# Four chained convolution and inverse layers: a new order of VectorE's and GpSimd's work, shorter root corrections, split load signals

### What is the reference?

```python
def _gn(v, G=8, eps=1e-05):
    g = v.reshape(B_, G, C_ // G, H_, W_)
    m = jnp.mean(g, axis=(2, 3, 4), keepdims=True)
    s = jnp.var(g, axis=(2, 3, 4), keepdims=True)
    return ((g - m) / jnp.sqrt(s + eps)).reshape(v.shape)

x = x + _L0_conv_ref(_gn(x), w0, b0)   # A: 3x3 convolution, zero padding
x = x + _L1_conv_ref(_gn(x), 5)        # B: inverse of every 128x128 image, 5 Newton-Schulz steps
x = x + _L2_conv_ref(_gn(x), w2)       # C: 3x3 convolution, circular (by FFT in the reference)
x = x + _L3_conv_ref(_gn(x), K)        # D: 3x3 convolution, last row and column zero

# B: absW = abs(W); scale = max column sum * max row sum
#    X = swapaxes(W, -1, -2) / scale
#    5 times: X = X @ (2 I - W @ X)
```

### What does the change do?

VectorE's list is dealt anew: A's statistics, weights and low parts move behind steps of B's first round, and D's weights and first low part ahead of its second round. In the last cycle D's statistics start in the first round. The stationary matrices of C and D are made in the prologue. Root corrections become three operations that give half the inverse root (the tap mask is doubled for it); for B two operations of that kind and an addition, at another place. Row statistics of B and C get buffers and PSUM regions of their own. GpSimd does z + z2 before U. C's first two window loads signal a semaphore each. TensorE's and ScalarE's lists follow.

```diff
-            tap[(row == r + dy), dy, r] = 1.0
+            tap[(row == r + dy), dy, r] = 2.0
...
+            sp.dma_start(cC.win[:, k0:k0 + regular, :], windows(OUT_ROWS * k0, regular))\
+                .then_inc(s_first_C[g] if g < 2 else cC.s_win, 16)
...
+        def half_rsqrt(dve, link, inv, ve, sd, t):
+            link(dve.reciprocal(t, sd))
+            link(dve.scalar_tensor_tensor(t, ve, t, sd, ALU.mult, ALU.add))
+            link(dve.reciprocal(inv, t))
...
+            if c is cC and g < 2:
+                act.wait_ge(s_first_C[g], at(16, b, 16))
...
         def act_norms(act, b, prev, nxt):
...
+            if isinstance(b, int) and b == 1:
+                high_parts(act, cC, 0, 0)
+                high_parts(act, cC, 0, 1)
...
         def dve_rows_B_end(dve, link, b):
-            row_stats_4(dve, link, sB_sd, tB, b)
-            link(dve.tensor_tensor(tB[:, 4, :], tB[:, 2, :], tB[:, 1, :], ALU.mult))
+            dve.wait_ge(sB_sd, at(1, b, 1))
+            link(dve.reciprocal(tB[:, 5, :], tB[:, 3, :]))
+            link(dve.tensor_tensor(tB[:, 1, :], tB[:, 2, :], tB[:, 5, :], ALU.mult))
+            link(dve.tensor_tensor(tB[:, 4, :], tB[:, 1, :], tB[:, 3, :], ALU.add))
...
         def dve_cycle(dve, i, prev, nxt, nxt2):
+            middle = prev and nxt
             dve_norms(dve, i, prev, nxt)
-            if nxt and prev:
+            if middle:
+                win_stats_1(dve, cA, i + 1, 2, 3)
+            dve_step(dve, i, 0, 0, 0)
+            if middle:
+                win_stats_2(dve, cA, i + 1)
+            dve_step(dve, i, 0, 0, 1)
+            if middle:
                 win_stats_3(dve, cA, i + 1)
-                win_weights(dve, cA, i + 1)
-                low_parts(dve, cA, i + 1, 0)
-                low_parts(dve, cA, i + 1, 1)
-            dve_step(dve, i, 0, 0, 0)
-            dve_step(dve, i, 0, 0, 1)
-            if nxt and prev:
-                low_parts(dve, cA, i + 1, 2)
-            if not prev:
-                for c in (cC, cD):
-                    for dy in range(TAPS):
-                        stationary(dve, c, dy)
+            if not nxt:
+                win_stats_1(dve, cD, i - 1, 0)
...
+            if middle:
+                low_parts(dve, cA, i + 1, 0)
+                dve_step(dve, i, 0, 3, 0)
+                dve_step(dve, i, 0, 3, 1)
+                for g in range(1, NG):
+                    low_parts(dve, cA, i + 1, g)
...
         def pool_powers(pool, b, r):
...
+            y_y2(0)
+            y_y2(1)
+            y_y2_z(0)
+            z_z2(0)
+            z_z2(1)
+            y_y2_z(1)
             pool_add(pool, b, 2 * r)
             pool_add(pool, b, 2 * r + 1)
...
             first_convs(dve)
+            for c in (cC, cD):
+                for dy in range(TAPS):
+                    stationary(dve, c, dy)
             dve.wait_ge(s_x1, 16 * n_x1)
             row_stats_1(dve, x1, st, sB_bn, 0, G)
```

More of the change, by code:

```diff
@@ L208, in build @@
         s_xsp1, s_xpool1 = sem("x_1_loaded_by_sp"), sem("x_1_loaded_by_pool")
+        s_first_C = [sem(f"win_C_group_{g}_loaded") for g in range(2)]
         s_x1d = sem("x1_rows_in_dram")
@@ L254, in build @@
         n_xs = NCHK + 2
-        n_x2 = NG + 1
+        n_x2 = NG - 1
         n_x3 = 5
@@ L302, in store_x2 @@
             if ch == 0:
-                wait(sp, cC.s_win, at(16 * n_x2, b))
+                wait(sp, cC.s_dl, at(NG, b))
             sp.wait_ge(s_x2, at(NCHK, b, ch + 1))
@@ L437, in win_stats_1 @@
                     dve.wait_ge(c.s_win, at(16 * n, turn, 16 * n))
-                for j in (range(3), range(3, 6), range(6, last))[part]:
+                for j in (range(3), range(3, 6), range(6, last), ())[part]:
                     if tail:
@@ L537, in high_parts @@
                     wait(act, cD.s_acc, at(NG, b - 2))
-                if c is cC:
-                    act.wait_ge(c.s_win, at(16 * n_x2, b, 16 * n_x2))
+            if c is cC and g < 2:
+                act.wait_ge(s_first_C[g], at(16, b, 16))
+            if c is cC and g == 2:
+                act.wait_ge(c.s_win, at(16 * n_x2, b, 16 * n_x2))
             act.activation(c.d[:, 0, k0:k0 + kn, 1:W + 1], c.win[:, k0:k0 + kn, :], ACT.Identity,
@@ L578, in row_stats_2, with row_sums, row_stats_3, row_var @@
             dve.tensor_tensor(sq, sq, halves[:, :, 2], ALU.add).then_inc(s_bn, 1)
-        def row_stats_3(dve, link, s_sum, s_ve, t, b):
-            dve.wait_ge(s_sum, at(2, b, 2))
-            link(dve.tensor_reduce(t[:, 4, :], row_ps[:, 2 * G:4 * G].rearrange("p (g a) -> p g a", a=2),
+        def row_sums(st):
+            return row_ps[:, 0:4 * G] if st is not st_C else win_ps[:, 320:320 + 4 * G]
+        def row_stats_3(dve, link, b):
+            dve.wait_ge(sB_sum, at(2, b, 2))
+            link(dve.tensor_reduce(tB[:, 4, :], row_sums(st)[:, 2 * G:4 * G].rearrange("p (g a) -> p g a", a=2),
                                    AX.X, ALU.add))
[L585 to L590, removed]
+            dve.tensor_scalar(tB[:, 2, :], tB[:, 4, :], EPS, None, ALU.add).then_inc(sB_ve, 1)
         def row_mean(pe, st, s_bn, s_sum, b):
             pe.wait_ge(s_bn, at(2, b, 1))
-            pe.matmul(row_ps[:, 0:2 * G], ones_mean[:, :],
+            pe.matmul(row_sums(st)[:, 0:2 * G], ones_mean[:, :],
                       st[:, :, :].rearrange("p g (a t) -> p (g a) t", t=3)[:, :, 1],
                       start=True, stop=True).then_inc(s_sum, 1)
-        def row_var(pe, s_bn, s_sum, b):
+        def row_var(pe, st, dev, s_bn, s_sum, b):
             pe.wait_ge(s_bn, at(2, b, 2))
-            pe.matmul(row_ps[:, 2 * G:4 * G], ones_var[:, :], dev[:, 1, :], start=True, stop=True)\
+            pe.matmul(row_sums(st)[:, 2 * G:4 * G], ones_var[:, :], dev[:, 1, :], start=True, stop=True)\
                 .then_inc(s_sum, 1)
@@ L735, in pe_norms @@
             for g in range(NG):
[L736 to L739, removed]
                 if prev:
@@ L787, in pe_cycle @@
             pe_square(pe, i, 0)
-            for k in range(1, POWERS):
-                pe_power(pe, i, 0, k)
+            if prev and nxt:
+                win_mean(pe, cA, i + 1)
+            pe_power(pe, i, 0, 1)
+            pe_power(pe, i, 0, 2)
+            if prev and nxt:
+                win_var(pe, cA, i + 1)
+            pe_power(pe, i, 0, 3)
             for j in range(1, APPLIED):
@@ L796, in pe_cycle @@
                     conv_group(pe, cA, i + 1, g, (cC, i - 1))
-                if prev and nxt and g == 2:
+                if prev and nxt and g == 3:
                     win_mean(pe, cD, i - 1)
@@ L802, in pe_cycle @@
             pe_square(pe, i, 1)
[L803 to L816, removed]
+            if not nxt:
+                win_mean(pe, cD, i - 1)
+            pe_power(pe, i, 1, 1)
+            pe_power(pe, i, 1, 2)
+            if not nxt:
+                win_var(pe, cD, i - 1)
+            pe_power(pe, i, 1, 3)
+            pe_apply(pe, i, 1, 1)
+            if prev and nxt:
+                conv_group(pe, cD, i - 1, 0, beside)
+            pe_apply(pe, i, 1, 2)
+            pe_apply(pe, i, 1, 3)
+            for g in range(1 if nxt else 0, NG):
                 if prev:
                     conv_group(pe, cD, i - 1, g, beside)
-                if nxt and g == 1:
-                    row_var(pe, sB_bn, sB_sum, i + 1)
-                if g == 2:
+                if nxt and g == 2:
+                    row_mean(pe, st, sB_bn, sB_sum, i + 1)
+                if nxt and g == 2 and not prev:
+                    row_var(pe, st, dev, sB_bn, sB_sum, i + 1)
+                if g == (3 if nxt else 2):
                     row_mean(pe, st_C, sC_bn, sC_sum, i)
-                if g == 3:
-                    row_var(pe, sC_bn, sC_sum, i)
+                if nxt and g == 4 and prev:
+                    row_var(pe, st, dev, sB_bn, sB_sum, i + 1)
+                if g == (4 if nxt else 3):
+                    row_var(pe, st_C, dev_C, sC_bn, sC_sum, i)
         def pe_end(pe):
@@ L849, in act_norms @@
                     conv_out(act, cC, b - 1, g)
[L850 to L853, removed]
         def act_step(act, b, r, k, s):
@@ L895, in act_cycle @@
                     act_U(act, i, 1)
-            if nxt and prev:
-                for g in range(3, NG):
+                if prev and nxt and k == 2:
+                    win_sqrt(act, cA, i + 1)
+            if prev and nxt:
+                for g in range(NG):
                     high_parts(act, cA, i + 1, g)
@@ L901, in act_cycle @@
             act_U(act, i, 3)
-            for g in range(NG):
-                if nxt and prev:
+            if prev and nxt:
+                for g in range(NG):
                     conv_out(act, cA, i + 1, g)
[L905 to L908, removed]
+                    if g == 4:
+                        high_parts(act, cD, i - 1, 0)
+                    if g == 5:
+                        high_parts(act, cD, i - 1, 1)
+                        win_sqrt(act, cD, i - 1)
```

(149 more changed lines are left out.)

63 lines of the change are left out of this document (24 added, 39 removed).

### What does the profiler show before the change?

The page is one execution under the profiler, slowest core; times in us unless marked ns, Lnnn a source line. Parts: engine busy times, 40 slices in busy tenths (PEclk is TensorE's granted clock), DMA queues, the critical chain, the costliest instruction groups (busy, mean ns, idle before and its releaser), DMA issues.

```text
span 713.8 us, 12749 instructions
## 1 busy us (share of the span) xinstructions
PE 605.0 (85%) x3880; PEld 509.4 (71%) x3880; DVE 538.2 (75%) x1550; ACT 342.6 (48%) x681; POOL 242.5 (34%) x315
## 2 busy tenths in 40 slices
PE   0685687799889999999989998999999998977656
PEld 0455686598769787789769886879768876966444
DVE  3765877869978897979887897889797777396560
ACT  0344522574457446555358336645555545622332
POOL 5020622162513550193216351265016231550202
PEclk9998898999999999999999999999999999987888
DMA  5250044055144424344314424442423332300432
GB/s 152 60 157 20 1 121 140 0 125 165 52 129 106 142 75 132 87 114 144 110 54 118 146 79 114 108 139 84 126 71 86 119 101 71 81 31 30 128 93 59
DMA packets 85859, 69.07 MB, mean 97 GB/s; under 512 B 7886, under 2 KB 77166, under 8 KB 84910
## 3 DMA queue, kind: packets, MB, share of 16 engines
q1 hardware_dynamic: 82366, 63.98, 31.5%
q0 software_dynamic: 3456, 4.63, 2.5%
HBM read 31.84 MB, written 25.30 MB: 80 GB/s over the span
## 4 chain that ended last, share of the span: by engine, by line
PE 30%; issue 29%; DVE 17%; POOL 12%; DMA 4%; ACT 3%; SPq 3%; POOLq 0%; DVEq 0%; ACTq 0%
PE conv_ps L624 19%; PE V_ps L754 6%; PE R_ps L754 4%; POOL RX L1186 3%; POOL RC L1181 2%; POOL U L1174 2%; POOL d_C L656 2%; DMA x<-x_dram 1%; POOL RC L1190 1%; DVE st L562 1%; DVE d_A L512 1%; SPq L272 1%; DVE d_C L512 1%; POOL win_A L272 1%; DVE sums L953 1%
## 5 line engine op out<-in xcount | busy, mean ns | idle before, releaser
L624 PE MATMUL conv_ps<-d_C,w_C 128*96 128x512 f32 (+1 forms) x486 | 116.8, 391 | 24.0 <-POOL d_C L656 15.8
L624 PEld LDWEIGHTS conv_ps<-d_C,w_C 128*96 128x96 f32 x486 | 74.8, 166 | 55.0 <-issue 13.9
L1181 POOL TENSOR_TENSOR RC<-RY 128x512 f32<-128x512 f32 x32 | 41.7, 1323 | 208.1 <-ACT RY L858 208.1
L624 PE MATMUL conv_ps<-d_A,w_D 128*96 128x512 f32 (+1 forms) x432 | 103.0, 388 | 4.4 <-DVE w_D L505 3.9
L656 POOL TENSOR_TENSOR d_C<-d_C,ones_all 128x8 fp32r<-128x8 f32 (+1 forms) x96 | 25.9, 307 | 195.9 <-DVE d_C L512 195.9
L624 PE MATMUL conv_ps<-d_A,w_A 128*96 128x512 f32 (+1 forms) x378 | 88.2, 388 | 4.0 <-DVE d_A L512 4.0
L624 PEld LDWEIGHTS conv_ps<-d_A,w_D 128*96 128x96 f32 x432 | 66.2, 165 | 28.3 <-DVE w_D L505 4.0
L624 PEld LDWEIGHTS conv_ps<-d_A,w_A 128*96 128x96 f32 x378 | 59.1, 166 | 25.9 <-DVE w_A L505 4.0
L645 ACT ACTIVATE out_D<-conv_ps,col_D 96x508 f32<-96x508 f32 (+1 forms) x48 | 31.0, 646 | 89.9 <-PE conv_ps L624 89.5
L1011 DVE TENSOR_TENSOR VT<-V_ps,V 128x512 f32<-128x512 f32 x64 | 42.7, 683 | 39.9 <-PE V_ps L754 39.7
L858 ACT ACTIVATE RY<-R_ps 128x512 f32<-128x512 f32 x64 | 37.8, 590 | 56.0 <-PE R_ps L754 55.9
(11 more groups left out here) (189 smaller groups left out, 1215.5 us busy)
## 6 DMA issues: line engine op xcount, KB each, us to landing
win_C<-rows_dram SPq DMA_DIRECT2D x40, 256.0 KB, 4.0
x<-x_dram SPq DMA_DIRECT2D x16, 512.0 KB, 4.3
rows_dram<-x SPq DMA_DIRECT2D x32, 256.0 KB
y<-out_D SPq DMA_DIRECT2D x160, 48.0 KB
win_D<-out_C SPq DMA_DIRECT2D x7, 1056.0 KB, 6.8
x_dram<-out_A SPq DMA_DIRECT2D x35, 192.0 KB, 2.1
win_A<-x SPq DMA_DIRECT2D x84, 64.0 KB
win_A<-x POOLq DMA_DIRECT2D x56, 64.0 KB, 2.7
```

Of the source, the lines that this page charges most:

```text
L624: ins = pe.matmul(conv_ps[g % 2][0:OP, 0:kn, :], c.w[:, wp, dx * OP:(dx + 1) * OP], c.d[:, dp, k0:k0 + kn, dx:dx + W], start=n == 0, stop= ...
L1181: pool.tensor_tensor(RC[s][:, :, :], RY[s][:, :, :], RY2[s][:, :, :], ALU.add).then_inc(s_half, 1)
```

### What were the times without the change?

| | before |
|---|---|
| device time, median of 3 (us) | 718.91 (718.31 to 720.0) |
| the profiled execution's own time, its span (us) | 715.86, 713.8 |
| TensorE matmul, busy | 605.0 us, 85% |
| VectorE, busy | 538.2 us, 75% |
| ScalarE, busy | 342.6 us, 48% |
| GpSimd, busy | 242.5 us, 34% |
| mean granted TensorE clock | 0.962 |

### What was predicted before the run?

TensorE was taken to bound the middle, chains through VectorE the first and last batches. Gains of 6 + 4 + 11 + 6 + 2 = 29 us, less some 4 us for collisions, gave 694 us, range 680 to 708 us.

### Did it help?

Change in run time: -4.8%.

| | before | after |
|---|---|---|
| device time, median of 4 (us) | 719.33 (718.31 to 720.0) | 685.13 (682.25 to 685.61) |
| the profiled execution's own time, its span (us) | 715.86, 713.8 | 685.61, 683.8 |
| TensorE matmul, busy | 605.0 us, 85% | 598.3 us, 87% |
| VectorE, busy | 538.2 us, 75% | 530.6 us, 78% |
| GpSimd, busy | 242.5 us, 34% | 231.5 us, 34% |

The ratio is 0.9517 (95% interval 0.9488 to 0.9547): 34.2 us faster. The two profiled executions differ by 30.0 us, since that of before ran 3.5 us under its median.

The account below looks back on a forecast made before the run.

Parts of the forecast that it names:

- Stationary matrices out of batch 0: Prologue: C's and D's ten stationary operations move ahead of the row statistics, overflowing idle time by about 3 us; gain 6 us.
- The other 4 us of the prologue term: Prologue and batch 1: B's root end off the norms' start, V's copies before C's high parts; about 4 us more.
- Shorter Newton chains are worth little by themselves: Middle cycles: the shorter Newton chains by themselves were claimed to be worth little; no separate size given.
- Middle cycles: Six whole cycles: waits for VT (13.0 us) and C's pads (10.0 us) beyond the ends' shrink; half counted, 11 us.
- collisions: VectorE, 75% busy: new collisions should take some 4 us back from the summed gain of 29 us.
- Last batch: D's statistics into the first round: 6 us of 4.8 + 3.9 us waits and half clock; 2 us from C's pads.
- The last wait for C's pads: Last batch: 2 us gained of the last wait of 5.8 us for C's pads.
- Slower by late low parts or row statistics: Six cycles: A's low parts and B's row statistics, later on VectorE, stall TensorE 5 us each; about 731 us, chance 0.07.

### Why was the prediction right in direction and range, and where it missed?

The forecast was 694 us, a gain of 25 us; measured were 685.1 us, a gain of 34.2 us (ratio 0.9517). There is no single cause. Undone one at a time in the changed kernel, the stationary matrices of C and D, moved from batch 0 into the prologue, are worth 6.8 us, the shorter root corrections 7.6 us and the earlier statistics of D in the last cycle 7.3 us, each to about 3 or 4 us: about 22 of the 34 us in all. The shorter roots bring about as much without the rest (7.7 us), D's statistics don't. The other 12 us were not taken apart by runs.

1. **Stationary matrices out of batch 0: right.** Forecast 6 us. With these ten operations put back between the Newton steps the kernel lost 6.8 us, and TensorE's wait of 6.9 us came back. Batch 0 as a whole went from 63.5 to 53.4 us, and back to 60.9. The forecast let the operations overflow the prologue's idle time by 3 us; they took 0.46 us each there, against up to 1.42 us between the Newton steps, and ended 0.88 us before the load that the row statistics wait for. (Between the steps they ended at 87.9 us, not at 86.95 as the forecast has it, which read the eighth of the ten as the last; the wait is the same.) The other 4 us of the prologue term came out near 3: the wait of TensorE for the sums of the norms fell from 4.1 to 1.0 us, as B's root left their front, but batch 1 stayed at 82.3 us: its wait of 3.8 us for the copies of V gave way to one of 2.1 us for C's pads and a new one of 1.6 us for RZ.

2. **"Shorter Newton chains are worth little by themselves": wrong, the clearest miss.** With the shorter roots alone the kernel before became 7.7 us faster (ratio 0.9874), and with operations added back the changed kernel lost 7.6 us. In the kernel before they save 0.8 us in each middle cycle and 2.5 us in the last stretch. In the middle the step that failed is the wait: the roots stand on VectorE's list with C's low parts behind them, and TensorE waited up to 0.9 us a cycle for these, 3.8 us in all. The shorter roots alone removed this wait, and the operations added back in the changed kernel brought 2.3 us of it back. The forecast gave no row for calling the chains slack. In the changed kernel's middle cycles they are worth less than in the old one: 0.4 us each in batches 3 to 5.

3. **Middle cycles: right sum, wrong reason.** Forecast 11 us of waits less 4 us of collisions, 7; measured 6.4 us in batches 2 to 6. That they agree is luck. The shorter roots alone gave 4.0 us there, so the new order is left with about 2.4 us (a difference, not a run). The forecast took half of 23.0 us of waits for C's pads and VT; of these 5.8 us lie in the last cycle (4.1 for VT, 1.7 for the pads), and the 17 us of the middle went nearly whole: 1.7 us for C's pads and 1.6 us for VT a cycle. In their place TensorE waits 1.7 and 1.8 us in every cycle, because A's window fixes and weights now run while GpSimd adds, at 1.2 to 1.4 instead of 0.15 to 0.52 us each. With three quarters of GpSimd's RC and RX additions left out in the first round the same order of operations ran 20.6 us faster than the changed kernel and both waits vanished. So the term that was mis-sized is the collisions: the forecast set 4 us aside for them, and the two waits make about 21 us in six cycles.

4. **Last batch: rows misread, mechanism incomplete, size too small.** Forecast 8 us, measured 12.4 (124.0 to 111.6 us). The forecast gave 6 us to moving D's statistics ahead in the last cycle, from TensorE's waits for D's variance (4.8 us) and D's weights (3.9 us) and the half clock behind them. But 1.3 us of the first and all of the second stand before D of the last batch itself, after that cycle, out of the move's reach; they are 1.3 and 3.4 us in the changed kernel too. Within its reach were a wait of 3.4 us for the variance, which is gone, the matmuls at half clock behind it (3.76 us for 16, 2.05 us now), and the wait of 4.1 us for VT, which the forecast had counted with the middle; it is 3.1 us now.

   With the move undone in the changed kernel the last stretch lost 6.2 us, so that the 6 us came out near is luck. With the two moves alone in the old kernel, the stationary matrices' and this one, that stretch gained only 0.4 us: the wait of 3.4 us went, and the one for VT grew from 4.1 to 7.0 us, behind the old root's products at 0.8 to 1.2 us each, the weights, the first low part and half of C's row statistics. By the traces the root (3.3 us there, 0.6 us in the changed kernel) and those last two pieces (2.0 us there, none now) are what sets these 7.0 us apart from the 3.1 us of the changed kernel; they were not run apart. Another 3.1 us of the 12.4 come ahead of the second round, where waits of 1.7 us for C's pads and 1.8 us for the first residual went and one of 1.0 us for VT came. The last wait for C's pads fell from 5.8 to 3.6 us, as forecast (2 us).

5. **Slower by late low parts or row statistics: did not come.** No wait of TensorE for A's low parts stands in the middle cycles. Row statistics did hold it once, in batch 0: they waited 1.9 us for their load, and TensorE 2.8 us for the VT behind them and 2.1 us for the statistics.

The page "SBUF — State Buffer" of the Trainium skill, section "Who interferes with whom", states that VectorE instructions with two SBUF inputs contend with GpSimd instructions that read SBUF, and that those with one input, outside the two-port modes, do not. The traces agree in the main: between two single-column products that took 1.20 and 1.00 us beside GpSimd's additions, an operation with one input took 0.15 us. The section also counts casts among the operations that can enter such a mode; a cast of 128 x 288 took 0.31 us alone and 1.27 us beside the additions.

### What carries over to other kernels?

When one engine's stream stretches another engine's operations, place the many small operations by what the other engine does at that moment, not by free slots in their own list: here a tiny product of VectorE costs 0.16 us in a quiet stretch and 1.2 us beside a stream of GpSimd's additions. Before adding up waits, look where in the run each one stands: here a row of waits was counted for a move that came before it. Count a dependent chain by its operations and by how many of them take two operands, and look at the wait behind the one that is removed: a wait often moves to the next operand on the same list. Set-up work fits well into a stretch in which the engine waits for a transfer and its neighbour is quiet.

### What did the runs show of the hardware?

- VectorE's products on one column of 128 rows took 0.16 us alone and up to 1.20 us beside back-to-back additions of GpSimd of 1.25 us each: about as long as one addition, so that five operations in a row in D's statistics of the kernel before took 6.1 us instead of about 1 (one of them below). Not every one was stretched: a SCALAR_TENSOR_TENSOR of 128 x 288 took 0.51 us at a time when GpSimd added for U.

```profile
637.08 1.18 DVE L420 TENSOR_TENSOR col_D<-col_D,cst 128x1 f32<-128x1 f32 x1
```

- Only VectorE's side was stretched that much: the additions took a mean of 1.29 us in the changed kernel and 1.32 us before (RC from RY).
- Behind its long waits TensorE ran at the lower of its two clocks, and behind the short ones it did not: 16 matmuls took 3.75 us after the wait of 6.9 us, at a granted clock of 0.51, and 2.05 us after the wait of 1.7 us in each middle cycle, at 1.00.
- In two runs TensorE waited 2.6 and 3.6 us for the first row statistics, and the next 18 matmuls of the convolution took 5.98 and 4.95 us; in the kernel before it waited 1.9 us and they took 3.41 us. The stretch up to batch 0 was 2 to 3 us longer in these two runs, so stretches, not whole spans, compare small effects best.
